# An LSTM step on VectorE: where the loop's turn is cut, and how h's fp16 half is written

## What was changed

VectorE's loop is cut at another place. Before, a turn began with the wait for the score, MAX8 and FIND_INDEX8, and ended with h's rest. Now the first MAX8 and FIND_INDEX8 stand ahead of the loop, a turn begins with the load of the pick and ends with the next FIND_INDEX8, and the last turn is peeled off behind the loop. The order of VectorE's arithmetic is the same. Besides, h's fp16 half is computed from o and tanh(c) by the same kind of instruction that makes h in fp32, with fp16 output, and no longer as a copy of h; its wait for h falls away.

```diff
                 nc.vector.scalar_tensor_tensor(out=state[:, 4:8], in0=act_out[:, 12:16], scalar=H_SCALE, in1=tc[:],
                                                op0=ALU.mult, op1=ALU.mult).then_inc(h_ready, 1)
-                dve.wait_ge(h_ready, n)
-                nc.vector.tensor_copy(h_parts[:, :, 0], state[:, 4:8]).then_inc(h_hi_ready, 1)
+                nc.vector.scalar_tensor_tensor(out=h_parts[:, :, 0], in0=act_out[:, 12:16], scalar=H_SCALE, in1=tc[:],
+                                               op0=ALU.mult, op1=ALU.mult).then_inc(h_hi_ready, 1)
+
+            def new_h_lo(n):
+
                 dve.wait_ge(h_hi_ready, n)
                 nc.vector.tensor_tensor(h_parts[:, :, 1], state[:, 4:8], h_parts[:, :, 0], ALU.subtract
                                         ).then_inc(h_lo_ready, 1)
@@
-            def choose(t):
+            def choose():
 
                 dve.wait_ge(score_done, 1)
                 nc.vector.max(top[:], score).then_inc(top_ready, 1)
                 dve.wait_ge(top_ready, 1)
                 nc.vector.max_index(pick[:], top[:], score).then_inc(picked, 1)
+
+            def chosen():
+
                 dve.wait_ge(picked, 1)
                 s = dve.value_load(pick[0:1, 0:1], min_val=0, max_val=CELLS - 1)
                 dve.sem_inc(score_done, -1)
@@
                 new_h(n)
+                new_h_lo(n)
@@
             finish(0, None, 1)
-            with dve.Fori(1, STEPS) as t:
-                s = choose(t)
-                finish(s, t, t + 1)
+            choose()
+            with dve.Fori(1, STEPS - 1) as t:
+                finish(chosen(), t, t + 1)
+                choose()
+            finish(chosen(), STEPS - 1, STEPS)
```

## The program it belongs to

```python
def _L2_ffn_ref(x, W_ih, W_hh, b_ih, b_hh, W_sel, b_sel):
    def _lstm_activate(gates, c):
        i, f, g, o = jnp.split(gates, 4, axis=-1)
        c_new = jax.nn.sigmoid(f) * c + jax.nn.sigmoid(i) * jnp.tanh(g)
        h_new = jax.nn.sigmoid(o) * jnp.tanh(c_new)
        return (h_new, c_new)
    ...
    def step(carry, x_t):
        h, c = carry
        sel_in = jnp.concatenate([h, c, x_t], axis=-1)
        logits = sel_in @ W_sel.T + b_sel
        onehot = jax.nn.one_hot(jnp.argmax(logits, axis=-1), Sx, dtype=x_t.dtype)
        g_all = jnp.einsum('bi,sgi->bsg', x_t, W_ih) + jnp.einsum('bh,sgh->bsg', h, W_hh) + b_ih + b_hh
        g = jnp.einsum('bsg,bs->bg', g_all, onehot)
        h2, c2 = _lstm_activate(g, c)
        return ((h2, c2), h2)
```

## Baseline

| what | value |
|---|---|
| time, median of 3 | 6210.1 us |
| profiled execution: time, span | 6224.56 us, 6222.8 us |
| PE (matmul) busy | 5072.4 us, 82% |
| DVE busy | 2915.9 us, 47% |
| ACT busy | 1435.8 us, 23% |
| granted TensorE clock, mean | 0.936 |
| recurrent matmuls (L1476), first to last start | 2314.3 to 5481.6 us |
| L1476 PE: busy, idle before it | 1491.4 us, 527.1 us (517.4 of it until the pick, L1591) |
| L1547 DVE (sum of the banks): busy, idle before it | 792.1 us, 1131.5 us (941.0 of it until PE, L1476) |

### Profiler output for the unedited kernel

One profiled execution on the slowest core, in us unless ns is written; L12 is line 12 of the kernel. 1 busy time (PEld: TensorE's weight loads), 2 busy tenths in 40 slices (PEclk: granted clock), 3 DMA queues, 4 the chain that ended last, 5 costly groups with the idle time before them and its releaser, 6 DMA issues. The chain is left out here.

```text
span 6222.8 us, 266373 instructions
## 1 busy us (share of the span) xinstructions
PE 5072.4 (82%) x109528; PEld 3117.7 (50%) x109528; DVE 2915.9 (47%) x11498; ACT 1435.8 (23%) x4741; POOL 713.1 (11%) x1090
## 2 busy tenths in 40 slices
PE   8998777848999918888888888888888888867778
PEld 6643443314664415555555555555555555544444
DVE  4401443213554365555555555555555555554543
ACT  0000000002332332222222222222222222222312
POOL 0000660001652300000000000000000000011100
PEclk9999998979999959999999999999999999979877
DMA  0000111467444530000000000000000000000010
GB/s 10 21 27 14 38 35 49 98 125 261 122 115 131 167 130 9 11 9 9 9 9 9 11 9 9 9 9 9 9 9 11 9 9 9 8 24 37 31 48 9
DMA packets 147385, 262.15 MB, mean 42 GB/s; under 512 B 66540, under 2 KB 71490, under 8 KB 144743
## 3 DMA queue, kind: packets, MB, share of 16 engines
q1 hardware_dynamic: 62152, 158.01, 7.6%
q0 software_dynamic: 85152, 103.09, 7.1%
HBM read 176.82 MB, written 83.58 MB: 42 GB/s over the span
## 5 line engine op out<-in xcount | busy, mean ns | idle before, releaser
L1476 PE MATMUL bank<-lstm_w,step_h_parts 128*32 128x128 f16 x87360 | 1491.4, 223 | 527.1 <-DVE step_pick L1591 517.4
L1476 PEld LDWEIGHTS bank<-lstm_w,step_h_parts 128*32 128x32 f16 x87360 | 1273.7, 99 | 899.1 <-issue 634.2
L1547 DVE TRANSPOSE_TENSOR_REDUCE step_summed<-bank 128x4 f32 (+1 forms) x2500 | 792.1, 317 | 1131.5 <-PE bank L1476 941.0
L1471 PE MATMUL bank<-step_xg,step_rows 128*128 (+1 forms) x2500 | 759.4, 386 | 144.8 <-DMA step_xg<-lstm_xg 121.1
L1445 ACT ACTIVATE step_act_out<-step_summed,lstm_inv_scale 128x4 f32<-128x4 f32 x625 | 185.8, 297 | 1999.6 <-DVE step_summed L1547 1995.9
L1433 POOL COPY xnT<-step_state 128x4 f32 (+1 forms) x625 | 116.4, 186 | 3121.9 <-DVE step_state L1572 3121.9
L1108 PE MATMUL bank<-sum_parts,sum_hot 125*125 125x512 f16 x1600 | 347.4, 380 | 6.9 <-DVE sum_parts L1067 6.9
L1108 PEld LDWEIGHTS bank<-sum_parts,sum_hot 125*125 125x125 f16 x1600 | 219.2, 137 | 135.4 <-DVE sum_parts L1067 7.7
L538 POOL DMA_INDIRECT gcn_rows<-gcn_h_rows,gcn_idx x160 | 202.4, 1265 | 702.1 <-issue 701.5
L1251 PE MATMUL bank<-xg_w,xnT 128*125 128x512 f32 x640 | 277.2, 596 | 5.8 <-DMA xg_w<-in_c_w_ih 5.8
L1471 PEld LDWEIGHTS bank<-step_xg,step_rows 128*128 128x128 bf16 x2500 | 142.3, 97 | 269.3 <-issue 233.5
(11 more groups left out here) (373 smaller groups left out, 6311.6 us busy)
## 6 DMA issues: line engine op xcount, KB each, us to landing
rel_h<-rel_h_sb SPq DMA_DIRECT2D x39, 1024.0 KB, 4.3
lstm_xg<-xg_parts POOLq DMA_DIRECT2D x80, 375.0 KB, 8.8
step_xg<-lstm_xg SPq DMA_DIRECT2D x125, 240.0 KB, 3.3
xg_w<-in_c_w_ih SPq DMA_DIRECT2D x16, 1024.0 KB, 8.8
lstm_w<-in_c_w_hh SPq DMA_DIRECT2D x4, 4096.0 KB, 25.8
rel_z<-rel_z_sb POOLq DMA_DIRECT2D x8, 1250.0 KB, 23.0
rel_zg<-rel_z POOLq DMA_DIRECT2D x8, 1248.0 KB, 14.6
cheb_w<-in_L_gnn_weight SPq DMA_DIRECT2D x8, 1024.0 KB
```

Of the source, the lines that this page charges most:

```text
L1471: return nc.tensor.matmul(bank[:], rows[:, p, :], xg[:, at, :], start=True, stop=stop)
L1476: last = nc.tensor.matmul(bank[32 * q:32 * q + 32, 128 * s:128 * s + 128], h_parts[:, c, :], w[:, s, c, q, a, 128 * p:128 * p + 128], star ...
L1547: nc.vector.tensor_reduce(summed[:, 4 * p:4 * p + 4], bank[:, bass.ds(s * 128, 128)].rearrange("p (b r) -> p b r", r=32), X_AXIS, ALU.add, ...
```

## A guess before measuring

The prediction took nearly every LSTM step as a chain without slack, through VectorE where the change acts, with TensorE then nearly the limit. 624 turns x 0.25 us = 156 us gave 6054 us, range 6012 to 6130.

## Measured

The edit saved 4.6% of the run time.

The kernel took 5915.93 us (median of 4 runs, 5913.73 to 5921.91) against 6205.19 us before (median of 4 runs on the same chip, 6197.8 to 6211.66): 289.3 us less, ratio 0.9536, 95% interval 0.9524 to 0.9548.

What follows compares the result with a forecast made beforehand.

Steps and rivals of the forecast that it cites:

- the cause that it named: VectorE's loop: the jump back lies in the 0.29 us gap before MAX8; the change moves it behind FIND_INDEX8.
- the gain of a turn: Whole LSTM turn: TensorE takes the pick some 0.25 us earlier, counted over 624 turns as 156 us.
- MAX8 would follow the end of the subtraction (which makes h's fp16 rest) by 0.03 us, a gain of 0.26 us: VectorE before the search: MAX8 follows the subtraction by 0.034 us, as the cast idles behind its neighbour; 0.26 us gained.
- The product written straight to fp16 would save 0.03 to 0.04 us: VectorE, h's fp16 half: one wait of 0.03 us drops, and perhaps 0.01 us of duration.
- TensorE's sixteen f matmuls would be the limit, the pick be taken 0.25 us earlier at most: TensorE before the pick: f matmuls issue until about 4001.53, so it takes the pick some 0.25 us earlier.
- The jump would fit in VectorE's slack behind the search: VectorE, FIND_INDEX8 to first sum: the added 0.26 us mostly fits in the slack of 1.30 us, ended by TensorE.

## Review

### Why the prediction was wrong

The forecast was 6054 us, 156 us less than before, with a range of 6012 to 6130; the kernel took 5915.9, 289 us less. The direction was right, and so was the cause that it named: the jump back of VectorE's loop stood on the chain ahead of MAX8 (the instruction that begins the search for the largest score) and nearly vanishes behind FIND_INDEX8, which ends it. With the jump taken out of every second turn of the old loop, and nothing else changed, the kernel took 6077.8 us against 6203.8, and only the turns with a jump kept the idle time. The main cause of the 289 us is that jump: with the cut of the loop alone, h's fp16 half still a copy, the kernel took 5958.6 us against 6203.8, 245 us less. But the gain of a turn was put at 0.25 us, and it was 0.425 in the usual turns (4.990 to 4.565 us), 264 us in all; about 25 us more came from a term that the sum did not have. The steps, one by one:

- **MAX8 would follow the end of the subtraction (which makes h's fp16 rest) by 0.03 us, a gain of 0.26 us.** This term was mis-sized, and it is the first and largest miss. The idle time of 0.29 us before MAX8 counts from the end of the instruction ahead. But MAX8 doesn't read what the subtraction writes and waits for no result of it, so it need not come behind its end: with the cut alone it starts 0.08 us behind the subtraction's start, where it started 0.47 behind it before. The jump cost 0.39 us a turn, idle time plus lost overlap. The 0.03 us came from the copy to fp16, which did wait for its neighbour. With a wait for the product put back before the fp16 half and one for the subtraction before MAX8, the changed kernel took 6169.3 us, 253 more; that is more than the overlap alone, since the way behind the search grew by up to 0.16 us too, for a reason left open.
- **The product written straight to fp16 would save 0.03 to 0.04 us.** Mis-sized for the same reason: the saved wait lets two instructions overlap, and they start 0.08 us apart, not 0.20. With it alone in the old loop the search came 0.124 us earlier and the kernel took 6113.5 us, 90 us less. Beside the cut it adds only 0.07 us (0.460 against 0.392), as the score's matmuls then end last, and 43 us (5915.9 against 5958.6).
- **TensorE's sixteen f matmuls would be the limit, the pick be taken 0.25 us earlier at most.** Wrong. These sixteen start 0.96 us behind the end of tanh(c), before as after, and the search now ends just before they start (3808.63 and 3808.64 us in one turn), where it ended 0.46 us behind their start. Even so the way from the search's end to the chosen cell's first matmul stayed the same, 0.66 to 0.67 us in the turns where it is shortest, so the load of the pick and the branches run beside the sixteen. The search came 0.46 us earlier and the cell with it.
- **The jump would fit in VectorE's slack behind the search.** Nearly right. The first sum of a bank now comes no earlier than 1.49 us behind the search's end. That delays it by 0.20 us in the 195 turns in which TensorE is quickest and by 0.07 in 298. Most of it returns, since the later sums then find their banks ready: in the quickest turns the third sum, on which c waits, is 0.09 us late and the fourth not at all, and these turns lose just that 0.09 us (they went from 4.873 to 4.504 us, 0.37 less and not 0.46); the others lose next to nothing. The net cost is 0.46 - 0.425 = 0.035 us a turn, 22 us. With half of the jumps taken out of the changed kernel, half of the quickest turns were back at 1.30 us.
- **What the sum left out: TensorE's clock.** In the profiled execution before, 25 turns took about 6.6 us, each with a stretch of granted clock at the lower of the two levels (1.2 GHz) over its cell's matmuls, which took 3.10 to 3.50 us and not 1.92. Behind its first two turns the changed kernel has none. That is 40 of the 303 us between the two spans and, as what the usual turns leave over, an estimated 25 of the 289 us of the medians.

The Trainium skill, "Advanced Engine Details and Errata", section "Control Flow Timing", gives about 51 ns for a branch and 108 ns for a compare with branch. By that page's figure, as an estimate, a jump between two instructions would be worth at most some 0.11 us x 624 = 67 us; the rows here have 0.39 us for the whole turn of VectorE's loop in that place (what it does besides the branch has no rows), and the measurement decides.

The Trainium skill, "VectorE: DVE Perf Modes", section "The DRAIN you can't avoid", says that after every VectorE instruction "the next op does not start until the 8-stage pipe empties", and that in its measurement of eight tensor_copy the semaphores between them cost nothing extra. By that the wait taken from the fp16 product would be worth nothing. The rows here, with 128x4 operands, differ: 0.08 us from start to start without a wait where one lasts 0.16 us in the profile, 0.20 us with one, and 90 us of the kernel's time. The same section adds that an instruction that isn't held starts earlier, and with that part the rows agree.

### What to carry to other kernels

An idle time counted from the end of the instruction ahead understates what stands in the gap, where the next instruction doesn't need that result: price it from start to start, by a neighbour pair in the same trace that has no wait between them. In a chain that crosses engines, put a loop's jump where its engine is waiting for another anyway, and compare the slack there turn by turn, not on average. A semaphore wait on the own engine's last result can be worth taking away by computing the value twice from the older operands (90 us here, alone), as long as the other engine's part of the chain doesn't end later.

### What the runs showed of the hardware that was not expected

- Small VectorE instructions (128x4, and MAX8 of 8 values) overlap: starts 0.08 us apart at 0.16 to 0.18 us of duration without a wait, 0.20 to 0.21 with one, and 0.28 where MAX8 waited for the subtraction.
- A turn of a loop on VectorE cost 0.39 us from start to start of the neighbours (0.47 in each of the three kernels that had it there, 0.08 in the two without it).
- TensorE's granted clock fell for single turns, without any long stop of its work: in the kernel before it had idled 0.85 to 1.03 us before the cell of a long turn, in a usual pace of 5 us a turn, and 21 of the 25 long turns were among the 128 in which its way to the cell was over 0.88 us. The long turns behind the first two, in one profiled execution of each kernel, were 25 in the kernel before, at a usual turn of 4.99 us; 12 at 4.94 (two waits put back), 3 at 4.87 (fp16 product alone), 9 at 4.80 (every second jump gone), and none at 4.63, 4.57 and 4.56 (the three with the new cut and no extra waits). Shorter turns and fewer long ones go together only roughly, and the idle time before the cell does not decide it alone: with the two waits put back the long turns had 0.66 to 0.84 us of it, and in the kernel before the 195 quickest turns had 0.71 on average and none was long. What makes the clock fall in one turn and not in the next stays open.
